# One level of Strassen in the four encoder products of a DLRM tower: seven quarter products in place of eight

## The chip, the core and the metric

The kernel runs on one core of a Trainium2 chip. A core has five engines that run their own instruction queues beside each other: TensorE (PE in the profile, with its weight loads as PEld), VectorE (DVE), ScalarE (ACT), GpSimd (POOL) and SyncE (SP). They meet only through semaphores. SP and POOL issue DMAs here. The metric is the device time of one execution in microseconds, median of the runs.

## The reference, cut to what matters

The model is a recommendation tower. Its first part is two encoders over the same input `x` (1024 rows, 2048 columns):

```python
def enc(W1, b1, g, be, W2, b2):
    h = gelu(_ln(x @ W1.T + b1, g, be), approximate=False)
    return (h @ W2.T + b2).reshape(Bsz, N, D)
sr = enc(er_W1, ..., er_W2, er_b2)
si = enc(ei_W1, ..., ei_W2, ei_b2)
```

All four weights are 2048 x 2048 in float32, so the encoders are four products of 2048 x 2048 by 2048 x 1024, with a layer norm over 2048 features and a GELU between the first and the second of each. Attention over four tokens, an output projection, an interference stage and a head follow. The head also multiplies the raw `x` by rows of `W_top1`, so `x` and these weights must be kept in split form for it.

## The kernel before

**The number format.** Every large product is done in split float32: an operand is rounded to the matmul's own format (`hi`, an Identity activation on ACT into float32r) and the rest (`lo`, a subtraction on DVE) is kept beside it. A product is then three matmuls: hi by hi, hi by lo, lo by hi. One matmul takes a 128 x 128 weight block and 512 columns.

**The tiling.** Everything is transposed: features lie on the partitions, the 1024 batch rows in the free dimension. The encoders are 16 groups of 512 output features (`encoders`, line 70): groups 0 to 3 are `er_W1`, 4 to 7 `ei_W1`, 8 to 11 `er_W2`, 12 to 15 `ei_W2`. A group loops over 16 tiles of 128 input features (`k`). Its 512 x 1024 output fills all eight PSUM banks (four row blocks by two halves of the batch). One step `k` is 24 matmuls (lines 492, 493, 496) and takes one weight tile of 128 x 512.

**The operands.** The source (`x`, later `h`) is split once and stays in memory whole: `src_hi` and `src_lo`, 16 tiles each. A weight tile is loaded by SP (line 151), rounded by ACT (line 258), subtracted by DVE (line 357) and used by PE once. Four slots (`RING`) let this run ahead of PE: ACT may refill a slot once PE has used it (`w_used`).

**Between groups.** ACT copies each finished bank with its bias to `out_stage` (line 280), in `er_W1` and `ei_W1` also its square (line 276); DVE adds both into running sums for the layer norm (lines 376, 381); POOL stores the tile to `pre` in DRAM (line 188). Four small matmuls with a matrix of 1/2048 (line 508, `means`) turn the sums into means on all partitions; PE then waits until DVE has read them (`stats_dve`). At the "turn" groups 7 and 11, POOL loads `pre` back, DVE centres and scales it (lines 386, 389), ACT applies GELU (line 285), and both split it in place of the old source (lines 266, 362).

**The side work.** In groups 1 to 4 the weights `w_top` of the head are loaded, split (ACT line 311, DVE line 367) and stored (`top_w`, POOL line 205). The split `x` is stored from `src_hi` and `src_lo` as it lies there (`top_x`, POOL line 209).

**What sets the order.** Each engine's queue is written out by hand in program order; semaphores with fixed counts say when an instruction may go. Nothing is reordered by a scheduler.

Of the kernel before, what the change touches and what calls it, by code (L numbers as in the profile page):

```python
# [27 lines left out]
P = 128  # L28
B = 1024
# [39 lines left out]

def encoders(nc, io, scratch, keep):  # L70
# [3 lines left out]
    W1_GROUPS, GROUPS = 8, 16  # L74
    TURNS = (7, 11)
    MEANS = (4, 8)
    QUARTER = B // 4
    RING = 4
    SLOTS = 4
    EARLY = RING - 1  # L80
    HALF = B // 2
    TOP_AT = (4, 7, 10, 13)
    with ExitStack() as ctx:
        m = Mem(nc, ctx, "enc_")
        src_hi = m.sb("src_hi", [P, KT, B], F32R)
        src_lo = m.sb("src_lo", [P, KT, B], F32R)
        src_stage = keep["carry"][:, :, :].rearrange("p (s h) b -> p s (h b)", h=2)
        w_stage = m.sb("w_stage", [P, RING, D])
        w_hi = m.sb("w_hi", [P, RING, D], F32R)
        w_lo = m.sb("w_lo", [P, RING, D], F32R)  # L90
        out_stage = m.sb("out_stage", [P, 8, BANK])
        square = m.sb("square", [P, 2, BANK])
        stats = m.sb("stats", [P, 2, 2, B])
        bias = m.sb("bias", [P, GROUPS * GROUP])
        group_bias = m.sb("group_bias", [P, GROUP])
        ln_g = m.sb("ln_g", [P, 2 * KT])
        ln_b = m.sb("ln_b", [P, 2 * KT])
        mean_w = m.sb("mean_w", [P, P])
        top_hi = m.sb("top_hi", [P, 2, D], F32R)
        top_lo = m.sb("top_lo", [P, 2, D], F32R)  # L100
        acc = m.psum("acc", [P, 8, BANK])

        consts_in = m.sem("consts_in")
        w_in = [m.sem(f"w_in{i}") for i in range(RING)]
        src_in = [m.sem(f"src_in{i}") for i in range(SLOTS)]
        w_hi_done = m.sem("w_hi_done")
        w_ready = m.sem("w_ready")
        w_used = m.sem("w_used")
        bank_ready = m.sem("bank_ready")
        bank_free = m.sem("bank_free")  # L110
        norm_done = m.sem("norm_done")
        src_hi_done = m.sem("src_hi_done")
        src_ready = m.sem("src_ready")
        bias_set = m.sem("bias_set")
        gelu_done = m.sem("gelu_done")
        centred = m.sem("centred")
        squared = m.sem("squared")
        summed = m.sem("summed")
        stored = m.sem("stored")
        zeroed = m.sem("zeroed")  # L120
        stats_mm = m.sem("stats_mm")
        stats_dve = m.sem("stats_dve")
        stats_std = m.sem("stats_std")
        stats_read = m.sem("stats_read")
        pool_set = m.sem("pool_set")
        gathered = m.sem("gathered")
        top_in = [m.sem(f"top_in{i}") for i in range(2)]
        top_hi_done = m.sem("top_hi_done")
        top_split = m.sem("top_split")
        top_stored = [m.sem(f"top_stored{i}") for i in range(2)]  # L130
        x_stored = m.sem("x_stored")
# [3 lines left out]
        w_all = io["w_enc"]  # L135
        pre = scratch["pre"]
        used_before = lambda g, k: (w_used, 15 * g + k - 3) if k >= 4 else (
            (bank_ready, 8 * g) if k == 3 else (w_used, 15 * g + k - 2))

        def first(g):  # L140
            return isinstance(g, int) and g == 0

        @block.sync
        def _(sp):
            sp.dma_start(bias[:, :], io["b_enc"]).then_inc(consts_in, 16)
# [4 lines left out]
            def load(g, k):  # L150
                sp.dma_start(w_stage[:, k % RING, :], w_all[g, k]).then_inc(w_in[k % RING], 16)

            for k in range(RING):
                load(0, k)
            for k in range(RING, KT):
                sp.wait_ge(w_ready, k - RING + 1)
                load(0, k)
            with sp.Fori(1, GROUPS) as g:
                for k in range(KT):
                    sp.wait_ge(w_ready, 16 * g + k - RING + 1)  # L160
                    load(g, k)

        @block.gpsimd
        def _(pool):
            for k in range(SLOTS):
                pool.dma_start(src_stage[:, k, :], io["xT"][k]).then_inc(src_in[k], 16)
# [24 lines left out]
            def load_h(e, ks):

                for k in ks:
                    pool.wait_ge(src_ready, KT * (e + 1) + k - SLOTS + 1)
                    pool.dma_start(src_stage[:, k % SLOTS, :], pre[4 * e + k // 4, k % 4]).then_inc(src_in[k % SLOTS], 16)

            def load_top(t):
                if t >= 2:
                    pool.wait_ge(top_stored[t % 2], 32 * (t // 2))
                pool.dma_start(top_lo[:, t % 2, :].bitcast(F32), io["w_top"][t]).then_inc(top_in[t % 2], 16)  # L200

            def store_top(t):
# [4 lines left out]
            def store_x(k):
                for part, tile in enumerate((src_hi, src_lo)):
                    pool.dma_start(scratch["top_x"][k, part], tile[:, k, :].bitcast(F32)).then_inc(x_stored, 16)

            pool.wait_ge(src_ready, KT)
            for g in range(MEANS[0]):
                store(g)
                load_top(4 * g)
                load_top(4 * g + 1)
                for k in range(4 * g, 4 * g + 4):
                    store_x(k)
                store_top(4 * g)
                load_top(4 * g + 2)
                store_top(4 * g + 1)  # L220
                load_top(4 * g + 3)
                store_top(4 * g + 2)
                store_top(4 * g + 3)
            for e, turn in enumerate(TURNS):
                with pool.Fori(MEANS[e], turn - 1) as g:
                    store(g)
                pool.wait_ge(stored, 16 * 8 * (turn - 1))
                pool.wait_ge(stats_dve, 8 * e + 8)
                load_h(e, range(SLOTS))
                store(turn - 1)  # L230
                load_h(e, range(SLOTS, KT))
                store(turn)
            pool.wait_ge(stored, 16 * 8 * (TURNS[1] + 1))
            pool.wait_ge(src_ready, 3 * KT)
            for i, (kind, a, b) in enumerate(ATT_START[:8]):
                slot = keep["carry"][:, i, :]
                if kind == "s":
                    pool.dma_start(slot.rearrange("p (n b) -> p n b", n=NT),
                                   pre[8 + 4 * a:12 + 4 * a, b, :, 0:CB].rearrange("n p b -> p n b")
                                   ).then_inc(gathered, 16)  # L240
                else:
                    pool.dma_start(slot, io["w_qk"][a, b]).then_inc(gathered, 16)
            with pool.Fori(TURNS[1] + 1, GROUPS) as g:
                store(g)
            pool.wait_ge(stored, 16 * 8 * GROUPS)
            pool.wait_ge(gathered, 16 * (1 + NT * CHUNKS + 8))
            for i in range(2):
                pool.wait_ge(top_stored[i], 16 * KT)
# [3 lines left out]
        def _(act):  # L252
# [2061 lines left out]
```

## Time and profile before

| | |
|---|---|
| median of 3 runs | 2913.67 us (2913.05 to 2915.22) |
| profiled execution | 2918.24 us |
| its span, first to last instruction | 2916.5 us |
| matmul instructions in the span | 14416 |
| of these in the encoders | 6144 of the products, 16 of the means |
| PE busy in the span | 2825.0 us (97%) |
| DVE, ACT, POOL busy | 1312.2, 1020.0, 238.4 us |
| moved by DMA | 311.04 MB, mean 107 GB/s |

A row of the trace gives a start and a duration, or, for a group of instructions, a count, a busy time and the mean time of one. Matmuls overlap in the records (each lasts 0.39 us and the next starts 0.23 us later), so the pace of PE is read from the distance of starts and not from durations. The same holds, less strongly, for DVE and ACT: an instruction may start before the record of the one ahead has ended.

### The profile page before, as it was taken

What the parts mean: (1) busy time and instruction counts of PE and PEld (TensorE: products, weight loads), DVE (VectorE), ACT (ScalarE), POOL (GpSimd) and SP (SyncE); (2) the same over time, 40 slices, a digit from 0 to 9 for tenths busy, and PEclk for the clock granted to TensorE, in tenths of its full rate; (3) what the DMA queues carried; (4) which work ended last, traced back from release to release, by engine and by line L of the source; (5) the groups of instructions that cost most, each with busy time, mean ns of one, the idle gap of its engine ahead of it and who ended that gap; (6) DMA issues with size and microseconds to landing.
All of it is one profiled execution on the core that took longest, in us unless ns stands there. A gap on an engine that the chain in (4) does not pass through costs nothing. (4 is left out here: it accounts for less than half of the span.)

```text
span 2916.5 us, 37971 instructions
## 1 busy us (share of the span) xinstructions
PE 2825.0 (97%) x14416; PEld 2319.0 (80%) x14416; DVE 1312.2 (45%) x1707; ACT 1020.0 (35%) x1444; POOL 238.4 (8%) x379
## 2 busy tenths in 40 slices
PE   8999999999999999999899999999899999999987
PEld 6888887888878888888688888888778788888765
DVE  4222123237221361111265454555432499999743
ACT  3222122235221351111254444333433444544453
POOL 2511010001000010000100000000000110110000
PEclk9999999999999999999999999999999999999989
DMA  5443342324223342222131111112577443443320
GB/s 182 170 164 114 134 174 73 105 83 143 63 73 105 98 146 73 79 76 78 56 114 39 49 50 58 58 58 72 149 222 220 137 134 112 137 134 111 112 83 29
DMA packets 175723, 311.04 MB, mean 107 GB/s; under 512 B 17042, under 2 KB 80546, under 8 KB 175396
## 3 DMA queue, kind: packets, MB, share of 16 engines
q1 hardware_dynamic: 139428, 187.31, 21.3%
q0 software_dynamic: 36224, 122.79, 12.2%
q8 instruction: 44, 0.72, 0.1%
q14 instruction: 27, 0.22, 0.0%
HBM read 210.94 MB, written 99.09 MB: 106 GB/s over the span
## 5 line engine op out<-in xcount | busy, mean ns | idle before, releaser
L492 PE MATMUL enc_acc<-enc_src_hi,enc_w_hi 128*128 128x512 f32 x2048 | 801.4, 391 | 19.5 <-DVE enc_w_lo L357 11.4
L493 PE MATMUL enc_acc<-enc_src_lo,enc_w_hi 128*128 128x512 f32 x2048 | 799.2, 390 | 0.0
L496 PE MATMUL enc_acc<-enc_src_hi,enc_w_lo 128*128 128x512 f32 x2048 | 632.3, 390 | 0.0
L357 DVE TENSOR_TENSOR enc_w_lo<-enc_w_stage,enc_w_hi 128x512 fp32r<-128x512 f32 x256 | 177.0, 693 | 944.4 <-ACT enc_w_hi L258 944.3
L258 ACT ACTIVATE enc_w_hi<-enc_w_stage 128x512 fp32r<-128x512 f32 x256 | 162.1, 634 | 992.6 <-PE enc_acc L496 991.4
L492 PEld LDWEIGHTS enc_acc<-enc_src_hi,enc_w_hi 128*128 128x128 f32 x2048 | 385.9, 188 | 107.8 <-issue 18.2
L496 PEld LDWEIGHTS enc_acc<-enc_src_hi,enc_w_lo 128*128 128x128 f32 x2048 | 385.7, 188 | 80.5
L493 PEld LDWEIGHTS enc_acc<-enc_src_lo,enc_w_hi 128*128 128x128 f32 x2048 | 386.1, 189 | 79.3
L905 PE MATMUL att_ps<-att_s_hi,att_w_hi 128*128 128x512 f32 x512 | 202.9, 396 | 15.2 <-DVE att_s_lo L777 12.9
L906 PE MATMUL att_ps<-att_s_lo,att_w_hi 128*128 128x512 f32 x512 | 200.1, 391 | 0.0
L907 PE MATMUL att_ps<-att_s_hi,att_w_lo 128*128 128x512 f32 x512 | 199.9, 390 | 0.0
L1774 PE MATMUL int_ps<-int_w_hi,int_a 128*128 128x512 f32 x384 | 150.3, 391 | 0.0
L1776 PE MATMUL int_ps<-int_w_hi,int_a 128*128 128x512 f32 x384 | 150.1, 391 | 0.0
L1775 PE MATMUL int_ps<-int_w_lo,int_a 128*128 128x512 f32 x384 | 150.1, 391 | 0.0
L188 POOL DMA_DIRECT2D pre<-enc_out_stage x128 | 69.4, 545 | 895.9 <-ACT enc_out_stage L280 886.4
L905 PEld LDWEIGHTS att_ps<-att_s_hi,att_w_hi 128*128 128x128 f32 x512 | 96.6, 189 | 37.7 <-issue 15.5
L1157 PE MATMUL out_ps<-out_x_hi,out_w_hi 128*128 128x512 f32 x256 | 101.2, 395 | 15.1 <-DVE out_x_lo L1131 8.5
L907 PEld LDWEIGHTS att_ps<-att_s_hi,att_w_lo 128*128 128x128 f32 x512 | 96.5, 189 | 20.5
L906 PEld LDWEIGHTS att_ps<-att_s_lo,att_w_hi 128*128 128x128 f32 x512 | 96.6, 189 | 19.2
L919 PE MATMUL att_ps<-att_w_hi,att_s_hi 128*128 128x512 f32 x256 | 101.5, 396 | 0.5 <-DVE att_q L793 0.5
L1158 PE MATMUL out_ps<-out_x_lo,out_w_hi 128*128 128x512 f32 x256 | 100.6, 393 | 0.0
L1159 PE MATMUL out_ps<-out_x_hi,out_w_lo 128*128 128x512 f32 x256 | 100.4, 392 | 0.0
(237 smaller groups left out, 4014.5 us busy)
## 6 DMA issues: line engine op xcount, KB each, us to landing
enc_w_stage<-w_enc SPq DMA_DIRECT2D x256, 256.0 KB, 2.7
pre<-enc_out_stage POOLq DMA_DIRECT2D x128, 256.0 KB, 2.6
keep_carry<-pre POOLq DMA_DIRECT2D x32, 512.0 KB, 3.6
mixed<-att_out_st SPq DMA_DIRECT2D x32, 512.0 KB, 3.1
attn<-out_out_st SPq DMA_DIRECT2D x16, 1024.0 KB, 4.7
keep_carry<-attn SPq DMA_DIRECT2D x32, 512.0 KB, 4.1
int_top<-top_x POOLq DMA_DIRECT2D x31, 512.0 KB, 4.8
int_top<-top_w POOLq DMA_DIRECT2D x31, 512.0 KB, 5.4
```

What stands on the lines that cost most here:

```text
L258: act.activation(w_hi[:, k % RING, :], w_stage[:, k % RING, :], ACT.Identity).then_inc(w_hi_done, 1)
L357: dve.tensor_tensor(w_lo[:, k % RING, :], w_stage[:, k % RING, :], w_hi[:, k % RING, :].bitcast(F32), ALU.subtract).then_inc(w_ready, 1)
L492: pe.matmul(acc[:, 2 * mt + h, :], hi, src_hi[:, k, cols], start=k == 0, stop=False)
L493: pe.matmul(acc[:, 2 * mt + h, :], hi, src_lo[:, k, cols], start=False, stop=False)
L496: last = pe.matmul(acc[:, 2 * mt + h, :], lo, src_hi[:, k, cols], start=False, stop=k == KT - 1)
L905: pe.matmul(ps[:, j, :], hi, s_hi[:, e, kt, :], start=kt == 0, stop=False)
L906: pe.matmul(ps[:, j, :], hi, s_lo[:, e, kt, :], start=False, stop=False)
L907: last = pe.matmul(ps[:, j, :], lo, s_hi[:, e, kt, :], start=False, stop=kt == DK - 1)
L919: pe.matmul(ps[:, v % 4, :], hi, w_hi[:, VR + e, kt, :], start=kt == 0, stop=False)
L1774: pe.matmul(out, hi, wh, start=comp == RE and kt == 0, stop=False)
L1775: pe.matmul(out, hi, wl, start=False, stop=False)
L1776: step = pe.matmul(out, lo, wh, start=False, stop=comp != RE and kt == DK - 1)
```

## The change

The four products are computed by Strassen's scheme, one level deep. Each weight matrix and each source is cut into quarters (1,1), (1,2), (2,1), (2,2): a weight quarter is 1024 output features by 1024 input features, a source quarter 1024 features by 512 batch rows. Seven products of sums of quarters give the four output quarters C11 to C22.

- A product is one 1024 x 1024 by 1024 x 512 matmul over all eight PSUM banks: 8 steps `k` of 24 matmuls. Per matrix there are 7 x 8 = 56 steps; in all 224 steps (`STEPS`), where before there were 16 x 16 = 256.
- The source is no longer kept split. Its raw quarters lie in `raw`, and for each step both operands are made fresh: SP loads one or two weight tiles of 128 x 1024 (512 KB each), DVE sums them (line 482) where the product wants a sum, DVE sums two source tiles (line 494) likewise, ACT rounds both (lines 390, 400), DVE subtracts both (lines 499, 506). Four ring slots hold split steps ahead of PE; three pairs of slots hold loaded weight tiles.
- Five of the seven products take a weight sum (M2, M5, M6, M1, M7) and five a source sum (M4, M3, M6, M1, M7).
- At step 1 of a product, DVE adds the eight banks of the product that has just ended into the C buffers (line 514): eight adds, after M3 and M1 sixteen, after M6 of the first two matrices none. After M2, M4, M5 and those M6 ACT copies the banks as well (line 428).
- The layer-norm sums are added tile by tile between steps (`stats_at`, lines 548, 553), the normalisation of `h` likewise (`h_at`, lines 560, 563, with GELU on ACT), from three steps ahead of matrices 2 and 3 on.
- As `x` is not kept split, `x` is split once more for the head (`tops_at`, ACT line 450, DVE line 568) during the products M2, M4 (one tile of 128 x 512 a step) and M3 (two a step) of matrix 0, through two small buffers, and stored by POOL. `w_top` is split through the same two buffers in matrices 2 and 3, at most one tile a step (M3 of matrix 3); there a tile is loaded by POOL once the store of the tile two before it has landed.
- All loops on the engines are written out; before, they were loops in registers.

The diff, cut to its core; the parts follow in the order SP (`load`), POOL (`store_top` and the loop that calls it), ACT (`split_top` and its loop), DVE (its loop), PE (`product`):

```diff
+M2, M4, M5, M3, M6, M1, M7 = range(7)
+
+W_OF = {M2: ((2, 1), ALU.add, (2, 2)), M4: ((2, 2),), M5: ((1, 1), ALU.add, (1, 2)), M3: ((1, 1),),
+        M6: ((2, 1), ALU.subtract, (1, 1)), M1: ((1, 1), ALU.add, (2, 2)), M7: ((1, 2), ALU.subtract, (2, 2))}
...
+ORDER = 2 * ((M6, M2, M4, M5, M3, M1, M7),) + 2 * ((M2, M4, M5, M3, M6, M1, M7),)
...
-        src_hi = m.sb("src_hi", [P, KT, B], F32R)
-        src_lo = m.sb("src_lo", [P, KT, B], F32R)
...
+        raw = m_.sb("raw", [P, 4, KH, HALF])
+        c_buf = m_.sb("c_buf", [P, 3, KH, HALF])
...
+            def load(s):
+                m, p, k = at(s)
+                if s >= PAIRS:
+                    sp.wait_ge(w_ready, s - PAIRS + 1)
...
+            def store_top(u):
+                pool.wait_ge(top_split, u + 1)
+                for part, tile in enumerate((top_hi, top_lo)):
...
+                    pool.dma_start(dst, tile[:, u % 2, :].bitcast(F32)).then_inc(top_stored[u % 2], 16)
...
+                for u in tops_at(s - 2):
+                    store_top(u)
+                    if u + 2 >= X_JOBS and u + 2 < X_JOBS + KT:
+                        load_top(u + 2)
...
+            def split_top(u):
+                if u < X_JOBS:
+                    x_there(act, 0, *top_tile(u))
+                    if u >= 2:
+                        act.wait_ge(top_stored[u % 2], 32 * (u // 2))
+                else:
+                    act.wait_ge(top_in[u % 2], 16 * ((u - X_JOBS) // 2 + 1))
+                act.activation(top_hi[:, u % 2, :], top_raw(u), ACT.Identity).then_inc(top_hi_done, 1)
...
+            for s in range(STEPS):
+                m, p, k = at(s)
+                split_w(s)
+                split_x(s)
...
+                for tile in stats_at(s + 1):
+                    square_tile(*tile)
+                if h_at(s - 1):
+                    gelu(*h_at(s - 1))
+                for u in tops_at(s):
+                    split_top(u)
...
+            for s in range(STEPS):
+                m, p, k = at(s)
+                split_w(s)
+                split_x(s)
+                if s + 1 < STEPS:
+                    sum_w(s + 1)
+                    sum_x(s + 1)
...
+                for tile in stats_at(s):
+                    add_stats(*tile)
+                if k == 1 and s >= KH:
...
+                    over, ended, _ = at(s - KH)
+                    if ended != M6 or over >= 2:
+                        for t in range(KH):
+                            add(over, ended, t)
...
+                if h_at(s):
+                    normalise(*h_at(s))
+                for u in tops_at(s - 1):
+                    split_top(u)
...
+            def product(m, p):
...
+                for k in range(KH):
+                    s = step(m, p, k)
+                    pe.wait_ge(w_ready, s + 1)
+                    pe.wait_ge(x_ready, s + 1)
...
+                        if k == 0:
+                            pe.wait_ge(bank_free, 8 * done + t + 1)
...
+                        pe.matmul(acc[:, t, :], w_hi[:, s % RING, rows], x_hi[:, s % RING, :], start=k == 0, stop=False)
+                        pe.matmul(acc[:, t, :], w_hi[:, s % RING, rows], x_lo[:, s % RING, :], start=False, stop=False)
```

Three places on two engines matter below. First DVE's queue before, in one of the groups 1 to 4 that also split a tile of `w_top`; `enc_w_lo` is the weight rest, `enc_top_lo` that of the head's operand:

```order
L357 TENSOR_TENSOR enc_w_lo<-enc_w_stage,enc_w_hi 128x512
L356 REGISTER_ALU
L357 TENSOR_TENSOR enc_w_lo<-enc_w_stage,enc_w_hi 128x512
L366 ISA
L367 TENSOR_TENSOR enc_top_lo<-enc_top_lo,enc_top_hi 128x512
```

and DVE's queue of the changed kernel in M3 of matrix 0 (steps 1 and 2), where two tiles of `x` are split per step for the head:

```order
L514 TENSOR_TENSOR enc_c_buf<-enc_c_buf,enc_acc 128x512 x8
L568 TENSOR_TENSOR enc_top_lo<-enc_raw,enc_top_hi 128x512 x2
L499 TENSOR_TENSOR enc_w_lo<-enc_w_more,enc_w_hi 128x1024
L506 TENSOR_TENSOR enc_x_lo<-enc_x_sum,enc_x_hi 128x512
L494 TENSOR_TENSOR enc_x_sum<-enc_raw 128x512
L568 TENSOR_TENSOR enc_top_lo<-enc_raw,enc_top_hi 128x512 x2
```

One 128 x 512 instruction a step has become five, one of them twice as wide, and the two splits for the head now stand in every step of M3.

On ACT's queue in the same steps the head's rounding (`enc_top_hi`, line 450, which waits for a store of the tile two before it) stands between the rounding of one step and that of the next:

```order
L390 ACTIVATE enc_w_hi<-keep_carry 128x1024
L400 ACTIVATE enc_x_hi<-enc_x_sum 128x512
L428 ACTIVATE enc_c_buf<-enc_acc,enc_bias 128x512 x8
L450 ACTIVATE enc_top_hi<-enc_raw 128x512 x2
L390 ACTIVATE enc_w_hi<-enc_w_more 128x1024
```

Before, four of the sixteen roundings of such a group had one behind them, and the split of `x` for the head needed none, since it was stored from where it lay.

The third place is DVE's queue in M2 of matrix 2, where the sums for the layer norm of matrix 1 (two tiles a step) and the normalisation of `h` (lines 560, 563) stand in one step:

```order
L499 TENSOR_TENSOR enc_w_lo<-enc_w_more,enc_w_hi 128x1024
L506 TENSOR_TENSOR enc_x_lo<-enc_raw,enc_x_hi 128x512
L482 TENSOR_TENSOR keep_carry<-keep_carry 128x1024
L548 TENSOR_TENSOR enc_stats<-enc_stats,enc_c_buf 128x512
L553 TENSOR_TENSOR enc_stats<-enc_stats,enc_square 128x512
L548 TENSOR_TENSOR enc_stats<-enc_stats,enc_c_buf 128x512
L553 TENSOR_TENSOR enc_stats<-enc_stats,enc_square 128x512
L560 TENSOR_TENSOR enc_raw<-enc_raw,enc_stats 128x512
L563 TENSOR_TENSOR enc_raw<-enc_raw,enc_stats 128x512
```

Nine instructions stand in a step there; before, the sums were added between groups and the normalisation stood in the two turn groups alone.

## Rows read from the trace of the kernel before

**Rows 1.** The encoders' window: us, busy PE PEld DVE ACT POOL, PEclk, DMA share, GB/s.
```profile
0.00:1432.00 1432.00, 1410.55 (x6160) 1158.78 (x6160) 420.98 (x529) 379.92 (x567) 175.53 (x300) 1.00 0.33 109
```

**Rows 2.** Instructions on the tile enc_acc: duration ns min/median/max, first and last start us.
```profile
L492 PE MATMUL enc_acc<-enc_src_hi,enc_w_hi x2048: 387/389/787, 11.4 to 1429.7; 128*128 128x512 f32 x187
...
L496 PE MATMUL enc_acc<-enc_src_hi,enc_w_lo x2048: 387/389/628, 13.3 to 1430.4; 128*128 128x512 f32 x187
```

**Rows 3.** Timeline of PE, one step of group 12: start us, us, instruction.
```profile
1181.73 0.39 PE L492 MATMUL enc_acc<-enc_src_hi,enc_w_hi 128*128 128x512 f32 x1
...
1187.17 0.39 PE L492 MATMUL enc_acc<-enc_src_hi,enc_w_hi 128*128 128x512 f32 x1
```

**Rows 4.** Waits: who waited for whom, us in total, times, longest us.
```profile
ACT enc_w_hi L258 <- PE enc_acc L496: 991.4, 233, 5.4
```

**Rows 5.** Timeline of PE at the first means.
```profile
454.37 3.67 PE L508 MATMUL enc_acc<-enc_stats,enc_mean_w 128*128 128x512 f32 x8 [0.70 <-ACT enc_out_stage L280]
...
460.62 0.49 PE L492 MATMUL enc_acc<-enc_src_hi,enc_w_hi 128*128 128x512 f32 x1 [2.58 <-DVE enc_stats L418]
...
461.24 0.63 PE L492 MATMUL enc_acc<-enc_src_hi,enc_w_hi 128*128 128x512 f32 x1
461.67 0.63 PE L493 MATMUL enc_acc<-enc_src_lo,enc_w_hi 128*128 128x512 f32 x1
```

**Rows 6.** Windows: behind the first means, a plain stretch, and DMA's busiest.
```profile
462.00:464.00 2.00, 2.00 (x6) 1.51 (x5) 2.00 (x5) 2.00 (x4) 0.54 (x1) 0.50 0.00 0
...
910.00:1000.00 90.00, 90.00 (x399) 74.55 (x398) 14.15 (x19) 15.30 (x26) 7.23 (x14) 1.00 0.32 103
...
110.00:130.00 20.00, 20.00 (x90) 16.53 (x90) 3.28 (x5) 3.12 (x6) 5.96 (x12) 1.00 0.97 369
```

**Rows 7.** Groups by shape: count, busy us, mean ns of one, idle before.
```profile
L362 DVE TENSOR_TENSOR enc_src_lo<-keep_carry,enc_src_hi 128x1024 fp32r<-128x1024 f32 x48 | 58.6, 1221 | 14.7 <-ACT enc_src_hi L266 14.7
L2102 DVE TENSOR_TENSOR head_amp<-head_ps,head_amp 128x512 f32<-128x512 f32 x4 | 2.5, 682 | 0.0
L266 ACT ACTIVATE enc_src_hi<-keep_carry 128x1024 fp32r<-128x1024 f32 x48 | 50.7, 1056 | 1.3 <-DMA keep_top_bias<-b_top 0.3
L280 ACT ACTIVATE enc_out_stage<-enc_acc,enc_group_bias 128x512 f32<-128x512 f32 x128 | 87.7, 712 | 21.8 <-issue 16.8 <-PE enc_acc L496 2.4 <-ACT enc_group_bias L269 0.9
L1990 ACT ACTIVATE head_act_a<-head_act_a,head_bias 128x512 f32<-128x512 f32 x8 | 6.5, 809 | 5.7 <-DVE head_act_a L2089 5.7
```

**Rows 8.** Timeline of ACT and DVE in the first turn group.
```profile
660.42 0.63 ACT L258 ACTIVATE enc_w_hi<-enc_w_stage 128x512 fp32r<-128x512 f32 x1 [2.57 <-PE enc_acc L496]
...
661.09 0.69 DVE L357 TENSOR_TENSOR enc_w_lo<-enc_w_stage,enc_w_hi 128x512 fp32r<-128x512 f32 x1 [1.22 <-ACT enc_w_hi L258]
661.70 1.22 DVE L386 TENSOR_TENSOR keep_carry<-keep_carry,enc_stats 128x1024 f32<-128x1024 f32 x1
662.95 1.23 DVE L389 TENSOR_TENSOR keep_carry<-keep_carry,enc_stats 128x1024 f32<-128x1024 f32 x1
664.09 1.22 DVE L362 TENSOR_TENSOR enc_src_lo<-keep_carry,enc_src_hi 128x1024 fp32r<-128x1024 f32 x1
```

**Rows 9.** Timeline of DVE and POOL: a first store of the head's operand.
```profile
117.42 0.69 DVE L367 TENSOR_TENSOR enc_top_lo<-enc_top_lo,enc_top_hi 128x512 fp32r<-128x512 f32 x1 [8.01 <-ACT enc_top_hi L311]
...
118.41 0.55 POOL L205 DMA_DIRECT2D top_w<-enc_top_hi  x1 [3.54 <-DVE enc_top_lo L367]
...
118.95 0.55 POOL L205 DMA_DIRECT2D top_w<-enc_top_lo  x1
```

**Rows 10.** DMA issues: queue, count, KB each, median us from issue to landing.
```profile
enc_w_stage<-w_enc SPq DMA_DIRECT2D x256, 256.0 KB, 2.7
...
top_x<-enc_src_hi POOLq DMA_DIRECT2D x16, 512.0 KB, 9.7
...
enc_top_lo<-w_top POOLq DMA_DIRECT2D x16, 256.0 KB, 3.2
...
top_w<-enc_top_lo POOLq DMA_DIRECT2D x16, 256.0 KB, 3.2
```

More of the change, by code:

```diff
@@ L79, in encoders @@
     SLOTS = 4
-    EARLY = RING - 1
-    HALF = B // 2
-    TOP_AT = (4, 7, 10, 13)
+    AHEAD = 3
+    X_JOBS = 4 * KH
+    MEANS_AT = M3
     with ExitStack() as ctx:
-        m = Mem(nc, ctx, "enc_")
-        src_hi = m.sb("src_hi", [P, KT, B], F32R)
-        src_lo = m.sb("src_lo", [P, KT, B], F32R)
[L87 to L131, printed above, removed]
@@ L133, in encoders, with at @@
+        top_hi_done = m_.sem("top_hi_done")
+        top_split = m_.sem("top_split")
+        top_stored = [m_.sem(f"top_stored{i}") for i in range(2)]
         block = ctx.enter_context(nc.Block())
[L135 removed]
         pre = scratch["pre"]
[L137 to L141, printed above, removed]
+        def at(s):
+            m, p, k = s // (PRODS * KH), s // KH % PRODS, s % KH
+            return m, ORDER[m][p], k
@@ new lines, in number, with step, sums, landed @@
+        def number(m, p):
+            return m * PRODS + ORDER[m].index(p)
+        def step(m, p, k):
+            return number(m, p) * KH + k
+        def sums(table, s):
+            return sum(len(table[at(i)[1]]) > 1 for i in range(s))
+        def landed(s):
+            return 16 * sum(1 + (len(W_OF[at(i)[1]]) > 1) for i in range((s + 1) % PAIRS - 1, s + 1, PAIRS) if i >= 0)
+        def pair(s, a):
+            slot = (s + 1) % PAIRS
+            return w_more[:, a, :] if slot == 2 else w_carried[:, slot, a, :]
@@ L148, in _ @@
             sp.dma_start(keep["top_bias"][:, :], io["b_top"]).then_inc(consts_in, 16)
[L150 to L161, printed above, removed]
+            for s in range(PAIRS, STEPS):
+                load(s)
@@ L167, in _ @@
+            for n in range(SLOTS):
+                load_x(n)
             nc.gpsimd.memset(mean_w[:, :], 1.0 / IN).then_inc(pool_set, 1)
@@ L207, in store_x @@
[L207 to L234, printed above, removed]
+            for s in range(STEPS):
+                m, p, k = at(s)
+                if k == 2 and s >= KH:
+                    over, ended, _ = at(s - KH)
+                    if ended in FINAL:
+                        store(over, FINAL[ended])
+                for u in tops_at(s - 2):
+                    store_top(u)
+                    if u + 2 >= X_JOBS and u + 2 < X_JOBS + KT:
+                        load_top(u + 2)
+                if h_at(s + SLOTS):
+                    load_h(*h_at(s + SLOTS))
+                if (m, p) == (0, M5):
+                    for i in range(NT):
+                        pool.indirect_dma_start(
+                            keep["strength"][:, (k * NT + i) * NT:(k * NT + i + 1) * NT], None, io[f"tbl_{i}"],
+                            bass.IndirectOffsetOnAxis(ap=keep["ids"][:, k, i:i + 1], axis=0)).then_inc(gathered, 16)
@@ new lines, in sum_x @@
+            def sum_x(s):
+                m, p, k = at(s)
+                op = X_OF[p]
+                if len(op) > 1:
+                    x_there(dve, m, op[0], k)
+                    x_there(dve, m, op[2], k)
+                    made = sums(X_OF, s)
+                    if made >= 2:
+                        dve.wait_ge(x_ready, max(i for i in range(s) if sums(X_OF, i + 1) == made - 1
+                                                 and len(X_OF[at(i)[1]]) > 1) + 1)
+                    dve.tensor_tensor(x_sum[:, made % 2, :], x_tile(op[0], k), x_tile(op[2], k),
+                                      op[1]).then_inc(x_summed, 1)
```

601 lines of the change are left out of this document (347 added, 254 removed).

## The prediction, made before the changed kernel ran

> **What bounds the kernel now.** I read the windows first: in the 1432 us of the encoders PE is busy for 1410.6 us at full granted clock, while DVE works 421 us and ACT 380 us [rows 1]. So the encoders are PE's, and the order of starts says at what pace: one step of 24 matmuls takes 1187.17 - 1181.73 = 5.44 us, or 0.227 us a matmul [rows 3]. The waits agree: ACT spends 991 us in waiting for PE to give a weight slot back [rows 4], so operands are ready long before use. 256 steps make 1392.6 us. The first matmul starts at 11.4, the last at 1430.4 [rows 2], so only some 26 us of the stretch are not matmuls at full pace. Most of these have a place: at each of the two means PE is held from 454.37 to 460.62, of which 3.67 us are the mean's own matmuls, and then starts at the lower clock level [rows 5, 6], together about 8.3 us each; the first matmuls of the kernel run at that level as well (some 2.8 us). About 7 us are left for the ends of groups.
>
> **What goes.** 7 products x 8 steps x 4 matrices = 224 steps of the same 24 matmuls, shapes unchanged: 1218.6 us, 174.1 us less. That is the whole gain if DVE, ACT and the DMAs keep 5.44 us a step and 43.5 us a product. The rest of this part asks where they don't.
>
> **The price of a step.** DVE's rows in a turn group give its pace when it has work: 661.70 - 661.09 = 0.61 us behind a 128x512 instruction, 664.09 - 662.95 = 1.14 us behind a 128x1024 one, 1.25 where the next needs the result [rows 8]. An operand in PSUM costs no more (0.68 us) [rows 7]. ACT rounds 1024 columns in 1.06 us [rows 7] and 512 in 0.63; from its end to DVE's start pass 0.04 us [rows 8]. A step with both sums costs DVE 2 x 1.14 + 2 x 0.61 = 3.5 us, but its weight sum ends at 2.97 and ACT's rounding of it at 4.1, and only then can DVE subtract: 4.1 us. With a weight sum only it is 4.1 too, with a source sum only 2.4. Eight adds take 4.9 us, sixteen 9.8. The heaviest ordinary product is M7: 9.8 + 8 x 4.1 + 1.2 for two tiles of the norm = 43.8 us against PE's 43.5; M1 has 42.6. So DVE goes from under a third of PE's time to nearly all of it, and hardly any work is free; I charge 2 us for all ordinary product ends. The adds themselves keep up: bank t is finished 0.68 us behind bank t-1, and even two adds a bank end 0.2 us after PE wants the eighth.
>
> **Three stretches where it does not fit.**
>
> First, M3 of matrix 0, where `x` is split for the head, two tiles a step through two buffers. The next rounding on ACT waits for a store, and the next step's weight rounding stands behind it. From DVE's start of a step: two subtractions and a source sum 2.36, first head tile done at 3.05, POOL starts 0.30 later (117.42 + 0.69 to 118.41) and issues four stores 0.54 apart [rows 9], the last at 4.97, landing 3.2 later [rows 10] at 8.17, then ACT 0.63 + 1.06 with three hand-overs: 9.9 us a step in place of 5.44. By the Trainium skill (DMA: Bandwidth & Descriptors, section "Anatomy of one DMA — SWDGE (gpsimd) path") a DMA takes 2.0 us and its bytes at 436 GB/s, an estimate of 2.6 us for such a store and of 34 us for what follows in this paragraph; the row has 3.2, so the row is used. With T the end of M5, step 2 starts on DVE at T + 9.0, six cycles later (T + 68.4) step 0 of M1; that step with its last head tiles takes 4.7, the next 3.5, then sixteen adds 9.8 and PE's last bank 0.7: step 0 of M1 ends at T + 87.1, and would have ended at 43.5 + 5.4 = 48.9. Loss 38 us. In M2 and M4 there is one tile a step, the loop spans two steps and takes 9.2 of 10.9 us: no loss.
>
> Second, the start of matrix 2. In M2 a step holds two tiles of the norm and the normalisation. ACT may square a tile only when DVE has added the one two before it, so DVE's work to the second tile's sums (5.4), then ACT's square 0.63, GELU about 0.7 (0.81 at the head [rows 7]) and rounding 1.06 lie in a row: 7.8 us a step. Counted from the end of M1: the adds of M7 can begin at 46.6, not 38.7, and step 0 of M2 ends 3.3 us late; step 7 is ready at 93.6 and M2 ends at 99.0, not 90.3; M4's step 0 gets its banks at 110.1, not 104.4. Together 17.7 us. From M5 on DVE is in time again.
>
> Third, M3 of matrix 3, one tile of `w_top` a step, but with a load behind the store: 4.4 on DVE, 0.30 + 0.54 + 3.2 for the store, 0.3 + 3.2 for the load [rows 9, 10], 1.8 on ACT: 13.7 us for two steps in place of 10.9, so 11 us over eight steps. Two steps lie ready, which covers them inside M3, but the sixteen adds at M6's step 1 then come late. I take 12, between 0 and 20.
>
> **The sum.** First matmul at 13.5 (two tiles of 512 KB and a sum stand before it, where it was one of 256 KB: +2.1; between +1 and +8) + 1218.6 + 2.8 slow start + 38.2 + 17.7 + 12 + means 2 x 3.7 (PE goes on with the other four banks while DVE reads, so no wait) + 2 ordinary ends + 3 for matmuls at the lower clock behind the waits of the first stretch = 1315 us, against 1430.6. Behind the last matmul the adds cost what the copies did, the last store is 1 MB, not 256 KB: +2. So 114 us less: 2918.2 - 114 = 2804 for the profiled execution, whose own time lies 4.6 us above the median of the runs; on the median 2913.7 - 114 = 2800. What the trace cannot show: weight loads of 512 KB, 1 MB a step at most (193 GB/s beside 103 in a plain stretch; the busiest stretch moved 369 [rows 6]). A load is issued three steps ahead and may take 12 us before it is late; between nothing and, at 9.7 us as the stores of `top_x` had it [rows 10], still nothing.
>
> **Rivals.**
>
> DVE is the bound. If its instructions cost their durations (0.69 and 1.22) and not their pace, M7's period is 11.0 + 8 x 4.3 + 1.4 = 46.8, M1's and the later M6's 45.4: 3.3 + 1.9 per matrix, 3.8 for the two M6, and 8 more in matrix 2: +33, 2833. For it: M7 and M1 have under 1 us to spare, and many waits are added. Against it: back-to-back rows in a turn group with ACT hand-overs do run at the pace used [rows 8].
>
> PE falls to its lower clock. After 2.58 us of idleness the matmuls came 461.67 - 461.24 = 0.43 us apart [rows 5], granted clock 0.50 [rows 6], which is 1.2 GHz: 10.3 us a step. In the three stretches PE waits 4.5, 2.4 and 1.4 us in each step. If it runs all of them at that level, M3 of matrix 0 costs 7 more, matrix 2's M2 8 x 2.5 = 20, matrix 3's M3 8 x 3.4 = 27: +54, 2854. Against it: the chains there are DVE's and ACT's, so a partial fall is hidden. The Trainium skill has it as a rule (TensorE: Matmul & The Clock Gate, section "HAM oscillation — how this bites in real kernels"): a PE that waits for its operand at every tile starts every tile at the low clock; the trace agrees for the one wait just named, and none here shows repeated ones.
>
> The head's splits bind nothing, if stores land sooner than in any row or DVE's order leaves more slack than I counted: without the first and third stretch, 2800 - 50 = 2750.
>
> Slower than before: the stores land late. The encoders' weights go from 67 to 384 x 0.52 = 201 MB, and M2 of matrix 0 asks for 1.5 MB in 5.44 us, 289 GB/s. `top_x` stores took 9.7 us [rows 10]. At 9.7 M3 of matrix 0 loses 7 x 6.5 = 46 more, M2 and M4 need 15.9 us for two steps and lose 16 x 2.5 = 40, matrix 3's M3 (two landings) 8 x 6.5 = 52: +138, 2938. It decides from about 8.6 us a landing on (114 of 138). Against it: those stores stood in a queue of eight, 4 MB together; 256 KB stores took 3.2, and as M3 slows, its traffic falls to 159 GB/s.
>
> **How the numbers follow.** Forecast 0.60 (own range 2775 to 2825), DVE bound 0.18, low clock 0.08, nothing bound 0.07, late stores 0.05, an unnamed loss that eats the gain 0.02. The low end, 2765, goes most of the way to the third rival, the high end, 2855, the first two rivals whole. A measurement of this kernel tells about 0.2% (6 us) from no change: faster 0.93, same 0.02, slower 0.05.
>
> **What would show it.** Right: 5376 matmuls of the products at 5.44 us a step in matrix 1; the last near 1315 us; steps of M3 in matrix 0 about 9.9 us apart, with ACT's line 450 waiting for the store `top_x`; DVE over 80% busy; steps of 7.8 us in M2 of matrix 2. Wrong: PE waiting for DVE in ordinary products (the first rival), weight sums (line 482) waiting for DMA, or a clock well below 1 in the encoders.

## The result, and the profile after

The changed kernel takes 2804.66 us (median of 4 runs, 2802.81 to 2805.01) against 2913.62 us: a ratio of 0.962, 95% interval 0.961 to 0.964. The forecast was 2800.

The first matmul starts at 11.8, the last at 1319.4 us (1430.4 before, [rows 2]), 1792 on each of three lines, 5376 in all. On the tile of the products' banks:

```profile
L638 PE MATMUL enc_acc<-enc_x_hi,enc_w_hi x1792: 387/389/793, 11.8 to 1319.0; 128*128 128x512 f32 x200
...
L640 PE MATMUL enc_acc<-enc_x_hi,enc_w_lo x1792: 387/389/628, 12.8 to 1319.4; 128*128 128x512 f32 x200
```

Windows (us; busy PE, PEld, DVE, ACT, POOL; granted clock; DMA share; GB/s) of the encoders, of M3 of matrix 0, of a plain stretch in matrix 1 and of 55 us at the start of matrix 2, most of them in its M2 (on PE from 675.0 to 731.0):

```profile
0.00:1320.00 1320.00, 1251.19 (x5392) 1021.91 (x5392) 1067.17 (x1361) 545.13 (x743) 181.63 (x287) 0.98 0.62 220
190.00:271.00 81.00, 51.64 (x192) 40.04 (x190) 34.89 (x48) 22.81 (x33) 17.04 (x31) 0.83 0.49 175
380.00:500.00 120.00, 120.00 (x531) 99.34 (x531) 92.22 (x119) 60.53 (x87) 1.51 (x2) 1.00 0.49 166
666.00:721.00 55.00, 48.31 (x198) 38.55 (x197) 49.33 (x69) 25.09 (x37) 10.19 (x18) 0.94 0.61 217
```

Against [rows 1], DVE's work went from 421 to 1067 us and stands at 81% of the stretch, yet in the plain stretch of matrix 1 PE works without a break. One step there, on PE's timeline, is 5.44 us as in [rows 3]:

```profile
405.90 0.39 PE L638 MATMUL enc_acc<-enc_x_hi,enc_w_hi 128*128 128x512 f32 x1
...
411.34 0.39 PE L638 MATMUL enc_acc<-enc_x_hi,enc_w_hi 128*128 128x512 f32 x1
```

All that PE waited for in the 1320 us (us, times, longest; 11.8 of the first line is the kernel's start):

```profile
PE enc_acc L638 <- DVE enc_x_lo L506: 36.6, 11, 11.8
PE enc_acc L638 <- DVE enc_c_buf L514: 26.6, 15, 13.3
PE enc_acc L638 <- DVE enc_c_buf L523: 5.3, 1, 5.3
```

And what the other engines waited for in it:

```profile
DVE enc_w_lo L499 <- ACT enc_w_hi L390: 186.1, 118, 7.8
...
ACT enc_w_hi L390 <- PE enc_acc L640: 134.8, 47, 4.1
...
ACT enc_top_hi L450 <- DMA top_x<-enc_top_lo: 90.5, 25, 7.8
```

The wait for a weight slot, 991 us in [rows 4], is 135: most of the lead of the operands over PE is gone. New are the 90.5 us of ACT's line 450, 25 waits for a store of the head's operand.

Taken from the starts of the matmuls, the products' lengths, where 8 steps of 5.44 are 43.5 us, in the order they run (us):

| matrix | products |
|---|---|
| 0 | M6 45.3, M2 43.5, M4 45.4, M5 43.6, **M3 81.5**, **M1 47.2**, M7 44.1 |
| 1 | M6, M2, M4 43.5 each, M5 with the means 46.6, M3 43.9, M1 44.1, **M7 47.5** |
| 2 | **M2 56.0**, M4 45.8, M5 46.6, M3 43.9, M6 44.1, M1 43.5, M7 44.1 |
| 3 | M2, M4, M5 43.5 each, **M3 55.4**, **M6 47.2**, M1 43.5, M7 44.1 |

What is printed bold lies in the three stretches of the prediction. M6 of matrix 0 has the slow start of the kernel; M4 of matrix 0, which was to lose nothing, loses 1.9 us. M3 of matrix 0 moves at steps of 9.8 to 10.6 us. One of them on the timeline (PE left out):

```profile
231.25 1.28 DVE L568 TENSOR_TENSOR enc_top_lo<-enc_raw,enc_top_hi 128x512 fp32r<-128x512 f32 x2
232.23 0.54 POOL L329 DMA_DIRECT2D top_x<-enc_top_hi  x1 [7.62 <-DVE enc_top_lo L568]
...
233.83 0.54 POOL L329 DMA_DIRECT2D top_x<-enc_top_lo  x1
236.71 0.63 ACT L450 ACTIVATE enc_top_hi<-enc_raw 128x512 fp32r<-128x512 f32 x1 [7.32 <-DMA top_x<-enc_top_lo]
237.91 0.63 ACT L450 ACTIVATE enc_top_hi<-enc_raw 128x512 fp32r<-128x512 f32 x1 [0.56 <-DMA top_x<-enc_top_lo]
238.44 1.04 ACT L390 ACTIVATE enc_w_hi<-keep_carry 128x1024 fp32r<-128x1024 f32 x1
...
239.51 1.23 DVE L499 TENSOR_TENSOR enc_w_lo<-keep_carry,enc_w_hi 128x1024 fp32r<-128x1024 f32 x1 [6.98 <-ACT enc_w_hi L390]
...
241.86 1.28 DVE L568 TENSOR_TENSOR enc_top_lo<-enc_raw,enc_top_hi 128x512 fp32r<-128x512 f32 x2
```

From split to split 10.6 us: POOL's four stores, the last issued at 233.83 and landed 4.0 us later, then ACT's held rounding (line 450), the weight rounding behind it (390), and DVE, idle for 6.98 us. A step of M2 in matrix 2:

```profile
661.14 1.22 DVE L499 TENSOR_TENSOR enc_w_lo<-enc_w_more,enc_w_hi 128x1024 fp32r<-128x1024 f32 x1
...
666.60 0.63 ACT L436 ACTIVATE enc_square<-enc_c_buf 128x512 f32<-128x512 f32 x1 [0.57 <-DVE enc_stats L553]
667.13 0.80 ACT L440 ACTIVATE enc_raw<-enc_raw,enc_ln_b,enc_ln_g 128x512 f32<-128x512 f32 x1
667.84 1.04 ACT L390 ACTIVATE enc_w_hi<-keep_carry 128x1024 fp32r<-128x1024 f32 x1
...
668.91 1.23 DVE L499 TENSOR_TENSOR enc_w_lo<-keep_carry,enc_w_hi 128x1024 fp32r<-128x1024 f32 x1 [1.08 <-ACT enc_w_hi L390]
```

668.91 - 661.14 = 7.77 us, square, GELU and rounding in a row on ACT as forecast; DVE is idle for only 1.08 of it. Of the DMAs of [rows 10], issue to landing:

```profile
keep_carry<-w_enc SPq DMA_DIRECT2D x256, 512.0 KB, 4.5
...
top_x<-enc_top_hi POOLq DMA_DIRECT2D x32, 256.0 KB, 3.0
top_x<-enc_top_lo POOLq DMA_DIRECT2D x32, 256.0 KB, 3.7
```

### The profile page after: what moved, and what is told of

Read it like the earlier page. It is cut to its first block and busy times, and to the rows that moved or that the text cites. A ratio compares the mean times of both kernels' runs of the same rounds, so it can differ in the third digit from the quotient of the medians.

```text
span 2803.2 us, 36211 instructions
## 1 busy us (share of the span) xinstructions
PE 2663.7 (95%) x13648; PEld 2180.1 (78%) x13648; DVE 1959.0 (70%) x2539; ACT 1184.7 (42%) x1620; POOL 243.1 (9%) x363
## 5 line engine op out<-in xcount | busy, mean ns | idle before, releaser
L638 PE MATMUL enc_acc<-enc_x_hi,enc_w_hi 128*128 128x512 f32 x1792 | 708.8, 396 | 68.6 <-DVE enc_x_lo L506 36.6
L639 PE MATMUL enc_acc<-enc_x_lo,enc_w_hi 128*128 128x512 f32 x1792 | 704.0, 393 | 0.0
L640 PE MATMUL enc_acc<-enc_x_hi,enc_w_lo 128*128 128x512 f32 x1792 | 703.2, 392 | 0.0
L638 PEld LDWEIGHTS enc_acc<-enc_x_hi,enc_w_hi 128*128 128x128 f32 x1792 | 340.4, 190 | 152.5 <-DVE enc_w_lo L499 40.5
L640 PEld LDWEIGHTS enc_acc<-enc_x_hi,enc_w_lo 128*128 128x128 f32 x1792 | 340.5, 190 | 71.6
L639 PEld LDWEIGHTS enc_acc<-enc_x_lo,enc_w_hi 128*128 128x128 f32 x1792 | 341.0, 190 | 70.3 <-issue 0.5
L390 ACT ACTIVATE enc_w_hi<-keep_carry 128x1024 fp32r<-128x1024 f32 x149 | 157.6, 1058 | 346.6 <-DVE keep_carry L482 258.6
L499 DVE TENSOR_TENSOR enc_w_lo<-keep_carry,enc_w_hi 128x1024 fp32r<-128x1024 f32 x149 | 182.0, 1222 | 122.3 <-ACT enc_w_hi L390 122.2
L514 DVE TENSOR_TENSOR enc_c_buf<-enc_c_buf,enc_acc 128x512 f32<-128x512 f32 x256 | 162.0, 682 | 42.0 <-PE enc_acc L640 42.0
L482 DVE TENSOR_TENSOR keep_carry<-keep_carry 128x1024 f32<-128x1024 f32 x107 | 130.4, 1219 | 10.1 <-DMA keep_carry<-w_enc 9.9
```

Of the source, the lines that this page charges most:

```text
L390: act.activation(w_hi[:, s % RING, :], pair(s, 0), ACT.Identity).then_inc(w_hi_done, 1)
L499: dve.tensor_tensor(w_lo[:, s % RING, :], pair(s, 0), w_hi[:, s % RING, :].bitcast(F32), ALU.subtract).then_inc(w_ready, 1)
L514: dve.tensor_tensor(c_buf[:, buf, t, :], c_buf[:, buf, t, :], acc[:, t, :], op).then_inc(count, 1)
L638: pe.matmul(acc[:, t, :], w_hi[:, s % RING, rows], x_hi[:, s % RING, :], start=k == 0, stop=False)
L639: pe.matmul(acc[:, t, :], w_hi[:, s % RING, rows], x_lo[:, s % RING, :], start=False, stop=False)
L640: last = pe.matmul(acc[:, t, :], w_lo[:, s % RING, rows], x_hi[:, s % RING, :], start=False, stop=k == KH - 1)
```

## The experiments

Each starts from the changed kernel; times are medians, ratios are against the kernel before, run beside them (2915 to 2916 us). Three questions: are the three stretches the whole loss, is each held by the loop that the prediction named or by DVE's work, and does DVE bound the rest?

**Spreading the x tiles.**

```diff
-            if m == 0 and p in (M2, M4):
-                return (k + KH * (p == M4),)
-            if m == 0 and p == M3:
-                return (2 * KH + 2 * k, 2 * KH + 2 * k + 1)
+            if m == 0 and p in (M2, M4, M3):
+                return ({M2: 0, M4: KH, M3: 20}[p] + k,)
+            if m == 0 and p in (M5, M1) and k % 2:
+                return ({M5: 2 * KH, M1: 28}[p] + k // 2,)
```

> The 32 x tiles of matrix 0 are split one per step in M2, M4 and M3 and one per two steps in M5 and M1; nothing else changes. In the changed kernel's trace M3 and M1 of matrix 0 take 81.5 and 47.2 us against 43.5 for eight steps at 5.44. Theory (a loop through two buffers: split, store, landing): with one tile per step a buffer has two steps, 10.9 us, for a loop of about 10 us, so M3 and M1 come to 44 to 46 us each and the kernel to 2764 to 2770. Rival (the added DVE and ACT work itself is what M3 has no room for): the same work then sits in M5 and M1, whose DVE work per step is as large, and the time stays above 2785.

Measured: 2780.55 us, ratio 0.954 (0.952 to 0.955), between the two expectations. M3 falls from 81.5 to 48.0, so two tiles a step were its trouble, but M5 rises from 43.6 to 52.0. What POOL does at the end of M5:

```profile
178.65 0.94 POOL L357 DMA_INDIRECT keep_strength<-tbl,keep_ids  x1 [0.30 <-issue]
...
185.38 0.95 POOL L357 DMA_INDIRECT keep_strength<-tbl,keep_ids  x1 [0.30 <-issue]
186.33 0.58 POOL L329 DMA_DIRECT2D top_x<-enc_top_hi  x1
186.90 0.58 POOL L329 DMA_DIRECT2D top_x<-enc_top_lo  x1
```

The tile in these two stores is the one that DVE split at 173.87 us, and the next rounding on ACT waits for them:

```profile
173.87 0.68 DVE L568 TENSOR_TENSOR enc_top_lo<-enc_raw,enc_top_hi 128x512 fp32r<-128x512 f32 x1
...
189.65 0.63 ACT L450 ACTIVATE enc_top_hi<-enc_raw 128x512 fp32r<-128x512 f32 x1 [8.76 <-DMA top_x<-enc_top_lo]
```

So DVE had written it by 174.6, and its stores go out at 186.3, nearly 12 us later, behind gathers. The second landed at 189.56, 2.7 us after its issue: the time went in the queue, not in the landing.

**Gathers out of the way.** The loop through the buffers is right if the rest goes with the gathers:

```diff
-                if (m, p) == (0, M5):
+                if (m, p) == (1, M2):
```

> As the run with the x tiles spread, and POOL's 32 indirect gathers of the strengths, which it issued in M5 of matrix 0 (1.22 us each and 0.30 between them, 49 us in that product of 43.5), are issued in M2 of matrix 1 instead. Theory (what the spread left, 8.4 us at the end of M5 and 2.7 + 3.6 around the end of M3, is stores that stood behind gathers in POOL's queue): M5, M3 and M1 of matrix 0 take 44, 44 and 44 us, and the kernel comes to 2762 to 2768. Rival (the stores' landing itself, or DVE's work with one tile more, holds M5): M5 stays over 48 us, and the kernel over 2774.

Measured: 2769.29 us, ratio 0.950 (0.948 to 0.951), 1.3 us above the expected span. M5 43.6, M3 45.0; M1 is still 47.2, of which its first step has 9.1. The queue was the cause of M5; the rest of the stretch, 1.5 + 3.6 us, is left to the last two runs.

**Four buffers, places unchanged.**

```diff
+        def top_at(part, u):
+            if u < X_JOBS and u % 4 >= 2:
+                return stats[:, 1, part, (u % 4 - 2) * HALF:(u % 4 - 1) * HALF].bitcast(F32R)
+            return (top_hi, top_lo)[part][:, u % 2, :]
...
-                    if u >= 2:
-                        act.wait_ge(top_stored[u % 2], 32 * (u // 2))
+                    top_free(act, u)
...
                 pool.wait_ge(top_split, u + 1)
+                if u >= 2:
+                    pool.wait_ge(top_stored[u % 2], 32 * (u // 2))
```

> The x tiles keep their places, two per step in M3, but go through four buffers in place of two (the two more lie in the statistics of the second mean, unused in matrix 0, which are cleared later); POOL still has at most one tile per parity under way. Theory (the wait for the store binds): ACT no longer waits for the store just issued, DVE's work of a step of M3 by the pace in its rows is 1.14 + 3 x 0.61 to 4 x 0.61 + 0.61 = 3.6 to 4.2 us of 5.44, and M3 falls from 81.5 to 44 to 50 us: 2763 to 2772. Rival (DVE and ACT work of two splits a step binds): M3 stays over 65 us and the kernel over 2788.

Measured: 2778.13 us, ratio 0.953 (0.951 to 0.954): M3 53.2, M1 47.2. Short of the expected 2763 to 2772, but far from the rival's 65 and 2788: the same splits, two a step on the same engines, fit where the store need not have landed. What is left, in M3:

```profile
ACT enc_top_hi L461 <- DMA top_x<-enc_top_lo: 20.4, 6, 5.7
...
POOL top_x L341 <- DMA top_x<-enc_top_lo: 13.8, 5, 4.9
```

The second line is this version's own rule, one tile per parity under way on POOL: my edit moved part of the wait from ACT to POOL.

**Spreading the w_top tiles.**

```diff
-            if m in (2, 3) and p == M1 and k % 2 == 0:
-                return (X_JOBS + k // 2 + 12 * (m == 3),)
-            if m == 3 and p == M3:
-                return (X_JOBS + 4 + k,)
+            if m in (2, 3) and p in (M6, M1) and k % 2 == 0:
+                return (X_JOBS + k // 2 + 4 * (p == M1) + 8 * (m == 3),)
```

> The 16 tiles of w_top are split one per two steps in M6 and M1 of matrices 2 and 3, none in M3 of matrix 3 (there eight came one per step). Theory (two buffers: split, store of 3.3 to 4.1 us, load of 3.2 us, 13.7 us per two tiles): a buffer then has four steps, 21.8 us, M3 of matrix 3 falls from 55.4 to 43.5 to 45 us and M6's first step from 9.1 to 6, together 13 to 15 us: 2790 to 2792. Rival (the loss moves along with the work, since M6 and M1 are the products with two sums): less than 6 us gained, over 2798.

Measured: 2791.16 us, ratio 0.958 (0.956 to 0.959). M3 of matrix 3 takes 43.5, M6's first step 5.9 in place of 9.1: as the theory had it. The loop of split, store and load was worth 15 us in these two products; what the load in it costs was not tried by itself.

**The start of matrix 2: order on ACT.**

```diff
-                for tile in stats_at(s + 1):
-                    square_tile(*tile)
                 if h_at(s - 1):
                     gelu(*h_at(s - 1))
+                for tile in stats_at(s + 1):
+                    square_tile(*tile)
```

> ACT takes the GELU of a step before the squares of the next step's statistics, in place of after them. Theory (in M2 of matrix 2 a step is one chain from the adds over ACT's square and GELU to its next rounding and DVE's subtraction, 7.8 us): the GELU, 0.80 us, leaves the chain, so M2 of matrix 2 falls from 56.0 by 3 to 6 us and the kernel to about 2800. Rival (DVE's work alone sets that product): no step of it changes by more than 0.3 us, 2804 to 2805.

Measured: 2801.46 us, ratio 0.961 (0.959 to 0.963); by the total alone not told from 2804.66, but in the trace M2 of matrix 2 has 53.2 in place of 56.0 (56.0 also in the four other runs that leave the start of matrix 2 alone) and its steps 7.1 in place of 7.8. The GELU was in the chain. Little came of it since DVE's own work is next: of the 7.1 us it is idle for 0.4.

**The start of matrix 2: fewer tiles there.**

```diff
-            if m < 2 and p == M7 and k in (4, 6):
+            if m == 0 and p == M7 and k in (4, 6):
                 return ((m, C22, k // 2 - 2),)
+            if m == 1 and p == M1 and k >= 3:
+                return ((m, C12, k - 3),)
+            if m == 1 and p == M7 and k in (3, 4):
+                return ((m, C12, k + 2),)
...
-            if m == 2 and p == M2 and k < 3:
-                return (1, C22, 2 * k + 2), (1, C22, 2 * k + 3)
-            if m == 2 and p == M2 and k < 7:
-                return (1, C12, 2 * k - 6), (1, C12, 2 * k - 5)
+            if m == 2 and p == M2:
+                return ((1, C12, 7),) * (k == 0) + ((1, C22, k),)
```

> The changed kernel with five of matrix 1's C12 tiles taken into its statistics in M1 and two in M7, where before two C22 tiles were taken in M7 and 14 tiles in M2 of matrix 2; M2 of matrix 2 then has nine, one per step and one more in its first. ACT's order stays. Theory (two tiles per step make the chain adds, square, GELU, rounding of 7.8 us, and DVE's own work of 6.6 us per step stands right behind it): with one tile a step DVE has 5.4 us of work beside M7's eight adds, M2 falls from 56.0 to 46 to 50 us, M4's first step comes back from 7.7 to about 6, M1 and M7 of matrix 1 grow by 0 to 4: 2793 to 2799. Rival (the loads and the normalising of the hidden layer hold M2, not the statistics): M2 stays over 54 us and the kernel at 2803 to 2808.

Measured: 2793.75 us, ratio 0.959 (0.957 to 0.961). M2 46.5, M4's first step 5.5, M7 of matrix 1 44.8, less than before, not more. A window that holds this M2 (669.3 to 715.8) and 9 us of M4:

```profile
670.00:725.00 55.00, 52.30 (x231) 42.97 (x231) 54.69 (x77) 30.25 (x43) 10.16 (x18) 1.00 0.63 227
```

DVE is busy for 54.7 of 55 us (in the changed kernel's M2 for 51.4 of 56): here the DVE bound of the first rival is real, and 5.4 us of DVE work a step just fits.

**Is DVE the bound elsewhere?**

```diff
                 split_w(s)
                 split_x(s)
+                dve.wait_ge(idled, s)
+                dve.tensor_tensor(idle[:, :], w_hi[:, s % RING, 0:416].bitcast(F32), w_hi[:, s % RING, 0:416].bitcast(F32), ALU.add).then_inc(idled, 1)
```

> The changed kernel with one more DVE instruction in every one of the 224 steps: a sum of two 128x416 parts of the rounded weights into a buffer that nobody reads (about 0.5 us by the 0.61 us pace of a 128x512). Theory (TensorE sets the pace of the ordinary products, DVE only three stretches and the ends where it adds 16 banks): ordinary products stay at 43.5 to 44.1 us; matrix 2's first product takes about 4 us more, M7 of matrix 1 and the steps after M3 some 1 to 2 more each; in all +5 to +20 us: 2810 to 2825. Rival (DVE bounds the encoder as a whole, as its 81% busy share would allow): nearly the whole 224 x 0.5 = 112 us appear, over 2880.

Measured: 2831.31 us, ratio 0.971 (0.970 to 0.973): +26.7 us, above my span and far from 112. DVE's row, and the plain stretch of matrix 1:

```profile
L601 DVE TENSOR_TENSOR enc_idle<-enc_w_hi 128x416 f32<-128x416 f32 x224 | 130.9, 584 | 0.0
```

```profile
380.00:500.00 120.00, 120.00 (x531) 99.36 (x530) 107.61 (x147) 59.01 (x83) 0.00 (x0) 1.00 0.50 174
```

131 us of DVE instructions were added, and in ordinary products PE still has no gap. The 26.7 appear where DVE was late before (M7 of matrix 1 +5.5, M2 of matrix 2 +4.0 and M4 +1.6, M3 of the matrices 0 and 3 +1.8 and +2.0), around M4 of matrix 0 (+3.1), and at ends with sixteen adds that were in time until then: M7 of matrix 0 +3.2, M6 of matrix 2 +3.1. I had left those ends out of the expectation.

**All together**, with GELU first:

> All of it together: x tiles spread, gathers moved to matrix 1, w_top tiles spread, GELU before the squares, statistics earlier. If the three stretches are separate losses, their gains add: 2804.7 less 40 (stretch 1) less 14 (M3 of matrix 3) less 8 to 13 (start of matrix 2) is 2738 to 2743. If they share a cause or one moves into the next, over 2750.

Measured: 2739.77 us, ratio 0.940 (0.939 to 0.942): the stretches are separate losses, and the gains add (35.4 + 13.5 + 3.2 + 10.9 = 63.0 from the runs above, 64.9 measured). M1's first step in matrix 0 is still 9.1 us long, behind a wait of 0.5 us, at a granted clock of 1.00.

**The last ends.** x tiles: none in the last two steps of M3, four in M1, two in M7; C12: one more tile in M1 of matrix 1.

```diff
-            if m == 0 and p in (M2, M4, M3):
+            if m == 0 and p in (M2, M4) or (m, p) == (0, M3) and k < 6:
                 return ({M2: 0, M4: KH, M3: 20}[p] + k,)
             if m == 0 and p in (M5, M1) and k % 2:
-                return ({M5: 2 * KH, M1: 28}[p] + k // 2,)
+                return ({M5: 2 * KH, M1: 26}[p] + k // 2,)
+            if m == 0 and p == M7 and k in (3, 5):
+                return (29 + k // 2,)
...
-                return ((1, C12, 7),) * (k == 0) + ((1, C22, k),)
+                return ((1, C22, k),)
```

> The kernel with all four edits together, with DVE emptied a little further ahead of three product ends: no x tile in the last two steps of M3 of matrix 0 (M1 takes them, M7 the two that this leaves), and one more C12 tile of matrix 1 in M1, so that M2 of matrix 2 has one statistics tile in each step. Theory (the 9.1 us of M1's first step are DVE's 16 adds, 16 x 0.60 = 9.65 us, begun late because DVE was behind with splits; the 2.9 us at the end of M2 of matrix 2 are DVE's work beyond 5.44 us a step): M1's first step of matrix 0 comes to about 6 us, M2's end loses 1 to 2 us, and the kernel to 2733 to 2738. Rival (the clock, slowed by the short wait ahead of it, makes that step long): the step stays at 9 us and the kernel at 2738 to 2742.

Measured: 2734.13 us over 5 runs, ratio 0.938 (0.936 to 0.939): the best version, 2.5% under the changed kernel. M1's first step is 6.0 us: it was DVE's sixteen adds begun late. They now begin 4.6 us before M1's first matmul, where in the run before they began 1.4 us before it. M2 of matrix 2 loses 2.0 us at its end. What PE still waits for in the encoders (11.7 is the start):

```profile
PE enc_acc L643 <- DVE enc_x_lo L511: 11.7, 1, 11.7
PE enc_acc L643 <- DVE enc_c_buf L519: 2.9, 11, 0.8
PE enc_acc L643 <- DVE enc_c_buf L528: 1.9, 1, 1.9
```

## Why the prediction was right

The terms of its sum, against the starts of the matmuls (us):

| term | predicted | measured |
|---|---|---|
| first matmul | 13.5 | 11.8 |
| 224 steps | 1218.6 | 1218.6 |
| slow start | 2.8 | 1.8 |
| M3 and M1 of matrix 0 | 38.2, and 3 for the clock | 41.6 |
| M4 of matrix 0 | 0 | 1.9 |
| start of matrix 2 | 17.7 | 4.0 + 12.5 + 2.2 = 18.7 |
| M3 and M6 of matrix 3 | 12 | 11.8 + 3.7 = 15.5 |
| the two means | 7.4 | 6.9 |
| other ends | 2 | 2.9 |
| last matmul | 1315 | 1319.4 |

The steps and the pace held to the digit, and each of the three loops was where it had been put. The step of 9.9 us in M3 came as 9.8 to 10.6: the last store of a step landed in 3.1 to 4.0 us there, not 3.2. DVE's last two turns of that loop, in which it also sums M1's first weights, took 11.8 and 11.4 us. So the sixteen adds of M3 began 80.1 us after the end of M5 (269.74 against 189.66), where the sum has 76.6 (68.4 + 4.7 + 3.5). The 3 us that I had added for the low clock therefore came true by luck: they are the loop's, and M1's first step takes 9.08 us here as it does in the run of all edits together, at full clock. The step of 7.8 came as 7.77; of the 18.7 at the start of matrix 2 more falls on the last step of M7 and M2's first, 6.4 against 3.3, and less on the steps between.

The mis-sized term is matrix 3, 15.5 us where I took 12: of the rows for `w_top` I took store and load at 3.2 each, where the stores took 3.3 and 4.1, and I had only a guess between 0 and 20 for the lead of two steps. Two steps of the loop took 13.0 to 15.0 us (13.7 forecast). The lead was to cover M3 itself, but it lasted for four steps, and 5.7 us were lost inside M3; the late adds took the other 9.8. M4 of matrix 0 was to lose nothing with 1.7 us to spare. It lost 1.9: ACT waits there twice for 7.5 us, for stores that took 6.5 us to land. In the experiments with the same two buffers and no added instruction M4 lost nothing where the second of these waits was 6.7 us or less, and 0.4 to 1.0 where it was 7.4 or more.

Behind the last matmul 2 us more were forecast, and 1483.8 stand against 1486.1. The kernels of the experiments, with the same code there, have 1484.7 to 1488.5, so one trace of each cannot show this term. The profiled execution, forecast at 2804 of its own time, took 2805.0; the offset to the median that I carried over from before (4.6) is 0.4 here, which is why the median is missed by 4.7 and the execution by 1. That 1 is luck too: the last matmul came 4.4 us later than forecast, and the rest was 4.3 us shorter.

The rivals. DVE as the bound: the pace, not the duration, decides, as the added instruction shows; the bound exists in M2 of matrix 2 and at the ends with sixteen adds. The low clock: it comes, and costs less than its 54. Behind the longest wait, at the end of M3, the matmuls of M1's first step run 0.43 us apart, the lower level of 1.2 GHz, and later in the same step at full pace again:

```profile
271.16 0.77 PE L638 MATMUL enc_acc<-enc_x_hi,enc_w_hi 128*128 128x512 f32 x1 [13.34 <-DVE enc_c_buf L514]
...
272.15 0.63 PE L640 MATMUL enc_acc<-enc_x_hi,enc_w_lo 128*128 128x512 f32 x1
272.58 0.63 PE L638 MATMUL enc_acc<-enc_x_hi,enc_w_hi 128*128 128x512 f32 x1
...
274.71 0.41 PE L640 MATMUL enc_acc<-enc_x_hi,enc_w_lo 128*128 128x512 f32 x1
274.96 0.40 PE L638 MATMUL enc_acc<-enc_x_hi,enc_w_hi 128*128 128x512 f32 x1
```

Over M3 of matrix 0, at a mean clock of 0.83, 29 matmuls go at that pace, 6 us in all, and most of it lies inside steps that the store loop sets. Over the whole of the encoders it is 75 matmuls and 15 us, far under the 54 even if all of it counted. From the start of M3 to M1's first step the waits of 4.7, 4.1, 3.6 and 13.3 us are followed by matmuls at the low level (granted clock 0.50 from 211 to 216 us, behind the first), those of 1.7 and 2.2 us by the full pace (1.00 from 221 to 226, behind the 1.7). The rule of the Trainium skill that stood with this rival (TensorE: Matmul & The Clock Gate, "HAM oscillation — how this bites in real kernels"), by which a tile behind a long enough wait starts at the low clock, fits the four steps of the first kind.

Late stores: medians of 3.0 and 3.7 us, far from the 8.6 from which that rival decided, but single ones of 6.5 in M4 of matrix 0, behind the 1.9 us above. One store of `top_w` took 9.5, at the end of M3 of matrix 3; the next split of a tile came 27 us after it had landed.

## What to carry to other kernels

When an engine is busy for about 30% of the time and a change gives it the work of an algorithm with fewer products, price the ordinary step, then look for the few steps that hold two jobs; 78 of the 89 us that PE lost beside its 224 steps were in such stretches, and moving those jobs gave back 70 us without a change to the products. A loop through two buffers is as long as split, queue, store landing and hand-overs together: spread its jobs until the distance covers that. What the added work used up is the lead: a job put into an idle product can still meet a queue there.

## What had not been expected

- POOL's queue as a bound: 32 gathers of 1.22 us with 0.30 us between them (49 us in a product of 43.5) held stores back, and through the buffer PE, for 8.4 us, though POOL is busy for 9% of the kernel.
- An end with sixteen adds turns from 0.5 us into 3.7 us of loss when DVE begins it late: a bank is freed only every 1.2 us, where PE takes one every 0.68.
- With 81% of DVE's time taken, a further 131 us of its instructions cost 26.7 us of the kernel's.
